# LSTM with a conditioned low-rank layer: h's columns as (batch, part), the projection tile with a value's four addends as neighbours

### What is the reference?

```
# x: (8, 512, 512), D = 512
x = x + low_rank_layer(x, cond)            # two 512x512 products, GELU, rank-8 terms per sample
xW = einsum('ntd,dg->ntg', x, Wx) + b      # g = 4*512: gates i, f, o, g
def step(carry, xw_t):                     # 512 steps in sequence
    prev_h, prev_c = carry
    a = xw_t + prev_h @ Wh
    i, f, o = sigmoid(a[:, :3 * 512]) in three parts;  g = tanh(a[:, 3 * 512:])
    next_c = f * prev_c + i * g
    next_h = o * tanh(next_c)
x = x + (all next_h)
```

### Which lines change?

The 32 columns of `h` go from (part, batch) to (batch, part). The transpose therefore delivers a sample's four columns next to each other. The tile `xw` goes from [half, time, gate x chunk x batch] to [half, gate x chunk, batch, time], with 20 time slots innermost, so that the four addends of a sum are four neighbouring words (16 bytes), and the next value's begin 80 bytes further. Writes of `h` and its remainders now step by 4 words from sample to sample (before: 8 neighbouring words), and the bias addition writes `xw` with a step of 20 words. The matmuls are the same.

```diff
-        xw = [sb(f"xw{i}", [P, 2, BT + LEAD, SLOT_W]) for i in range(2)]
-        stages = [xw[i][:].rearrange("p h t g -> p (h t g)")[:, 0:GATES * D] for i in range(2)]
+        xw = [sb(f"xw{i}", [P, 2, GATES * HC, B, BT + LEAD]) for i in range(2)]
+        stages = [xw[i][:].rearrange("p h k b t -> p (h k b t)")[:, 0:GATES * D] for i in range(2)]
...
-            lo = (part + 1) * B
-            return [tile[:, HC * nh:HC * nh + HC, lo:lo + B] for nh in pair]
-
-        h2, rest1, rest2 = (halves(h_sb, part) for part in range(PARTS))
+            of_part = tile.rearrange("p k (b q) -> p q k b", b=B)[:, part + 1]
+            return [of_part[:, HC * nh:HC * nh + HC] for nh in pair]
+
+        h2, rest1, rest2 = (halves(h_sb[:], part) for part in range(PARTS))
         h2_hi, rest1_hi = (halves(h_bits[:, :, :, 1], part) for part in range(PARTS - 1))
+
+        h_all = h_sb[:].rearrange("p k (b q) -> p q k b", b=B)[:, 1]
...
-                        dst = xw[par][:, nh, LEAD:, g * HG:g * HG + HG].rearrange("p t (c b) -> p c t b", b=B)
+                        dst = xw[par][:, nh, g * HC:g * HC + HC, :, LEAD:].rearrange("p c b t -> p c t b")
...
-                dst = xw[par][:, nh, s:s + LEAD].rearrange("p q (k b) -> p k q b", b=B)
-                nc.vector.transpose(dst, ps_rec[nh][:, 0:GATES * HU]).then_inc(turn_done[nh], 1)
+                nc.vector.transpose(xw[par][:, nh, :, :, s:s + LEAD], ps_rec[nh][:, 0:GATES * HU]).then_inc(turn_done[nh], 1)
...
-                src = xw[par][:, nh, s + 1:s + 1 + LEAD].rearrange("p q g -> p g q")
-                nc.vector.tensor_reduce(inputs[nh], src, AX.X, ALU.add).then_inc(inputs_done[nh], 1)
+                nc.vector.tensor_reduce(inputs[nh].rearrange("p (k b) -> p k b", b=B),
+                                        xw[par][:, nh, :, :, s + 1:s + 1 + LEAD], AX.X, ALU.add).then_inc(inputs_done[nh], 1)
...
-                stt(y_t[par][:, :, s * B:s * B + B], h_sb[:, :, B:2 * B], 0.5, x1_t[par][:, :, s * B:s * B + B],
+                stt(y_t[par][:, :, s * B:s * B + B], h_all, 0.5, x1_t[par][:, :, s * B:s * B + B],
```

### What did one profiled run look like?

One profiled execution on the slowest core, in us unless ns is written; L12 is line 12 of the kernel. 1 busy time (PEld: TensorE's weight loads), 2 busy tenths in 40 slices (PEclk: granted clock), 3 DMA queues, 4 the chain that ended last, 5 costly groups with the idle time before them and its releaser, 6 DMA issues. The chain is left out here.

```text
span 2676.6 us, 125786 instructions
## 1 busy us (share of the span) xinstructions
PE 2443.3 (91%) x57089; PEld 2112.3 (79%) x57089; DVE 1990.6 (74%) x8168; ACT 532.3 (20%) x2115; POOL 33.3 (1%) x12
## 2 busy tenths in 40 slices
PE   5689999999999999999999999999999999999996
PEld 2368888888888888888888888888888888888875
DVE  2147777777777777777777777777777777777776
ACT  2211122122112212211221121122112112211211
POOL 2200000000000000000000000000000000000000
PEclk8899999999999999999999999999999999999999
DMA  9910000000000000000000000000000000000000
GB/s 305 317 71 6 8 11 11 11 11 11 8 7 11 11 11 11 11 7 7 11 11 11 11 11 7 7 11 11 11 11 11 8 6 11 11 11 11 7 7 6
DMA packets 55665, 70.16 MB, mean 26 GB/s; under 512 B 11397, under 2 KB 44369, under 8 KB 54105
## 3 DMA queue, kind: packets, MB, share of 16 engines
q1 hardware_dynamic: 50056, 51.44, 6.3%
q10 hardware_dynamic: 5072, 10.67, 1.7%
HBM read 53.69 MB, written 8.39 MB: 23 GB/s over the span
## 5 line engine op out<-in xcount | busy, mean ns | idle before, releaser
L525 PE MATMUL ps_rec<-wh_parts,h_sb 128*32 128x256 bf16 x49152 | 1445.2, 274 | 161.0 <-DVE h_sb L745 153.3
L525 PEld LDWEIGHTS ps_rec<-wh_parts,h_sb 128*32 128x32 bf16 x49152 | 1222.3, 97 | 337.3 <-DVE h_sb L745 258.4
L714 DVE STREAM_TRANSPOSE xw<-ps_rec 128x256 f32<-128x256 f32 x1024 | 453.6, 443 | 284.7 <-PE ps_rec L525 284.7
L720 DVE TENSOR_REDUCE w_sb<-xw 128x64 f32<-128x256 f32 x1024 | 611.3, 597 | 17.6
L375 ACT ACTIVATE gates<-w_sb 128x64 f32<-128x64 f32 x1024 | 262.6, 256 | 1553.5 <-DVE w_sb L720 1553.5
L505 PE MATMUL ps_prep<-pool_region,wx_sb 128*128 128x128 f32 x4096 | 531.9, 282 | 0.9 <-DVE pool_region L699 0.9
L505 PEld LDWEIGHTS ps_prep<-pool_region,wx_sb 128*128 128x128 f32 x4096 | 478.4, 191 | 60.3 <-issue 60.0
L378 ACT ACTIVATE w_sb<-gates 128x16 f32<-128x16 f32 x1024 | 220.8, 216 | 477.8 <-DVE gates L731 477.8
L736 DVE SCALAR_TENSOR_TENSOR h_sb<-gates,w_sb 128x16 f32<-128x16 f32 x1024 | 173.5, 169 | 144.1 <-ACT w_sb L378 144.1
L726 DVE SCALAR_TENSOR_TENSOR w_sb<-gates 128x32 f32<-128x32 f32 x1024 | 196.2, 192 | 16.3
L741 DVE TENSOR_TENSOR h_sb<-h_sb 128x16 f32<-128x16 f32 x1024 | 179.0, 175 | 35.1
(11 more groups left out here) (96 smaller groups left out, 588.7 us busy)
## 6 DMA issues: line engine op xcount, KB each, us to landing
w_sb<-in_L_cond_W_dram SPq DMA_DIRECT2D x16, 2048.0 KB, 26.7
x_sb<-in_x_dram SPq DMA_DIRECT2D x512, 16.0 KB
out_dram<-w_sb SPq DMA_DIRECT2D x512, 16.0 KB
xw<-in_L_cond_Wh_dram ACTq DMA_DIRECT2D x16, 256.0 KB, 12.4
xw<-in_L_cond_Wx_dram ACTq DMA_DIRECT2D x16, 256.0 KB, 10.3
pool_region<-in_L_cond_W_dram SPq DMA_DIRECT2D x1, 1024.0 KB, 5.7
wx_sb<-in_L_cond_base_up_dram ACTq DMA_DIRECT2D x1, 1024.0 KB, 14.7
down_sb<-in_L_cond_base_down_dram ACTq DMA_DIRECT2D x4, 256.0 KB, 23.8
```

What stands on the lines that cost most here:

```text
L525: last = nc_mm(ps_rec[nh][GROUP * j:GROUP * j + GROUP, 0:GATES * HU], h_bits[:, c, :, 1], rhs[:, :, u0:u0 + HU], start=(first and w == 0), ...
L714: nc.vector.transpose(dst, ps_rec[nh][:, 0:GATES * HU]).then_inc(turn_done[nh], 1)
L720: nc.vector.tensor_reduce(inputs[nh], src, AX.X, ALU.add).then_inc(inputs_done[nh], 1)
```

### How long did it take before?

| | value |
|---|---|
| median of 3 runs | 2677.02 us (2675.12 to 2678.97) |
| the profiled execution, its time / its span | 2678.44 / 2676.6 us |
| PE, PEld, DVE, ACT busy | 91%, 79%, 74%, 20% |
| granted clock of TensorE, mean | 0.99 (1.00 within the steps) |
| window 1302.42 to 1307.29, one step | 4.87 us, PE 4.58 busy, DVE 3.54 busy |
| L714, transpose of a bank, 256 values a lane, x1024 | 443 ns, idle before 284.7 us, ended by PE |
| L726 / L731, products / cell, x1024 each | 192 / 175 ns |
| L736 / L741 / L745, h and its two remainders, 16 values, x1024 each | 169 / 175 / 171 ns |
| L764, h added to the output, 32 values, x512 | 183 ns |
| L707, bias added to a projection, 256 values, x256 | 417 ns |
| L375 / L378, tanh of gates / of the cell, x1024 each | 256 / 216 ns |
| L679, transpose of x, 512 values, x32 | 711 ns |

### What was expected?

The prediction took a loop through VectorE, containing both sums, to bound the steps. It gained 0.0875 us x 512 = 45 us and lost 11 us to the bias addition: 2677 - 45 + 11 = 2643 us, range 2600 to 2682.

### Faster or slower?

The kernel now needs 3.9% less time.

The kernel after took 2572.37 us (median of 4 runs, 2571.41 to 2572.96), the one before 2677.97 us; the ratio is 0.9607, 95% interval 0.959 to 0.9624. That is 105.6 us less, where 34 were forecast, and outside the forecast range of 2600 to 2682. The profiled execution's span fell from 2676.6 to 2570.8 us at practically the same granted clock (0.990 and 0.991).

The account below looks back on a forecast made before the run.

Parts of the forecast that it names:

- A sum gets 0.15 us shorter: VectorE's two sums a step: about 440 ns expected with runs of four instead of 597 ns, 0.15 us less for each.
- The first sum (half 0) is worth about 0.1 us a step: Second transpose only about 0.05 us earlier because of bank 1; with earlier gate tanh, products and cell about 0.1 us earlier.
- Both together are worth 0.20 us: Second sum ends 0.25 us earlier, but h then waits for the cell's tanh; together about 0.20 us a step.
- The loop that the prediction followed: Through VectorE: bank 0 complete, transpose, sum, transpose, products, cell, sum, h, remainders, then TensorE again.
- Up to six longer small operations in a row give back 0.1 us a step: Operations stepping by four words, before half 1 of h is ready: 10 to 25 ns more each, 0.1 us back.
- the 10 to 25 ns forecast: Estimated extra time of a small operation on 16 values, read and written with steps of four words.
- The four steps with 8 units gain at most 0.05 us: Steps with 16 matmuls between two rows of 96: TensorE already runs without idle time, so at most 0.05 us gained.
- The bias addition costs 11 us, once in 16 steps: Writes stepping by 20 words: 417 ns grows by 200 to 400; where it meets x's transpose, 32 x 0.35 = 11 us lost.
- the 12 other steps of a block: The 12 of 16 steps without 8 units: 0.1 us gained in each, after the small operations' cost.

### Why the prediction found the direction and missed the size

The main cause of the measured gain is the order in which the two sums of a step read their 256 words. With four neighbouring words to a sum instead of four words 256 bytes apart the sum takes 416 instead of 597 ns, and that alone, in the kernel before, gave 130.1 us (2547.4 against 2677.55 us). The rest of the change took back 25 us: h's columns in the order (batch, part) cost 20.3 us, measured by putting them back in the kernel after (2552.1 us), and the bias addition's scattered writes 5.4 us, measured in the same way (2567.0 us). 130.1 - 20.3 - 5.4 = 104.4, of 105.6 measured.

- **A sum gets 0.15 us shorter: slightly low.** It was expected at 440 ns and took 416, 0.18 us less.
- **The first sum (half 0) is worth about 0.1 us a step, as the transpose after it waits for TensorE's second PSUM bank: right.** With the order of neighbours in this sum alone the kernel before took 2628.1 us, 0.094 us a step less, and that transpose began only 0.02 us earlier, counted from the first.
- **Both together are worth 0.20 us, as h of half 0 then waits for the tanh of the cell: this step failed.** Both together gave 0.275 us a step. h did begin as soon as that tanh was there, but h of half 0 was not what held up TensorE. The loop that the prediction followed left one instruction out: VectorE's instructions run in the program's order, and between the two remainders of half 0, both of which TensorE needs, stand the products of half 1. They wait for ScalarE's tanh of half 1's gates, which waits for the second sum. Before the change that tanh ended at 1306.93, the products began at 1306.95, and the second remainder only behind them, at 1307.07, though the first had ended at 1306.92. Along this way nothing caps the gain: with the second sum alone in the new order its 0.18 us less became 0.176 us a step, and the kernel before took 2590.5 us.
- **Up to six longer small operations in a row give back 0.1 us a step: twice too much.** Each grew by 14 to 17 ns through the new order alone, inside the 10 to 25 ns forecast, but the kernel before with h's order alone took only 0.049 us a step more (25.4 us). The first two of the six, h of half 0 and its first remainder, lie in the shadow of the same tanh of half 1's gates: the products of half 1 began 0.40 us after h, as before. It is the same error a second time, with the opposite sign on each side of the sum: a delay on the way to those products was counted, and a gain on the way that sets them was not.
- **The four steps with 8 units gain at most 0.05 us: too low.** They took 4.77, 4.71, 4.72 and 4.77 us instead of 4.87, and gained 0.10 to 0.15 us. The absence of idle time was read as a bound. A row of matmuls lasts to the modelled end of its last: 16 of them took 2.05 us in the record at 282 ns each, so they began about 0.12 us apart, and the last was drawn about 0.16 us longer than the gap to a next one. A wait of this size vanishes in it. Before, the 96 matmuls began 0.06 us after the recorded end of such a row (1263.28 to 1263.34); in the kernel after they began 0.07 us before it (1165.84 to 1165.77). That these steps were not bound by TensorE showed in the profile before: they were as long as those with 6 or 7 units, 4.87 us. In the kernel after they are longer than their neighbours (4.64 us). The two of 4.71 and 4.72 us were as long in every kernel with the second sum shortened, whatever else differed: there TensorE does bound them. The other two still fell to 4.74 us with h's order put back.
- **The bias addition costs 11 us, once in 16 steps, where it meets the transpose of x: the place right, the size half.** It grew by 187 ns where 350 had been taken, and put back it gave 5.4 us. In the kernel before, this first step of a block was already the longest (5.02 us against 4.87). With the sums' order alone it fell to 4.57 us, so it gave 0.44 us where an ordinary step gave 0.275.

In us: the 12 other steps of a block gained 0.233 us on average, all costs included, instead of 0.1 (51 us of the difference; in an ordinary step 0.075 us of it come from the two sums and 0.05 from the small operations). The four with 8 units gained 0.124 instead of 0.05 (9.5 us). The forecast took another 11 us off for the bias addition, whose measured cost the 0.233 us contain already. That is the 71 us between 105 and 34. The right direction was no luck; the size missed because of the two steps around the products of half 1 and, less, the one on 8 units.

### What carries over to other kernels?

Where an engine's instructions run in the program's order, as VectorE's did here, write beside each operation of the loop what it waited for, other engines' operations included, and follow the way back from the last one: a shorter operation is worth what its own consumers were waiting for, and an intermediate result that arrives early proves nothing about the way through the instruction queued before the next. To see whether an engine bounds a kind of step, compare the lengths of steps with more and less of its work, not the idle column. And before turning all layouts for one fast reader, price the new patterns of the writers: here the reader's gain was 130 us, and 25 of it were paid back by two writers.

### What did the runs show of the hardware?

- VectorE's sum over words 256 bytes apart took (597 - 416) / 256 = 0.71 ns a word more than over runs of four. It took the same 416 ns whether the runs followed one another directly or lay 80 bytes apart. The Trainium skill, in "Vector Engine (DVE) Microarchitecture Reference", section 5.2, gives, for another instruction, 1.73 ns a column for one source hopping 4 KiB at each element, and 1.054 for runs of two or more adjacent words. An estimate of the surcharge from these two is 0.68 ns, and this trace agrees with its 0.71, at a hop of 256 bytes.
- The bias addition's writes with steps of 20 words (before: runs of 8) cost (604 - 417) / 256 = 0.73 ns a word more. The same table of the Trainium skill has 2.50 ns a column for writes that step by 24 words, an estimated 1.45 more than its 1.054 for neighbouring ones. At 20 words this trace shows half of that surcharge, and the measurement decides.
- A run of four words may begin at an odd word: the sums showed no difference between steps (0.42 us in both kinds). The transpose's writes did show one: about 0.47 us in every other step of the kernel after, 0.45 in those between. In the source the start moves by one word a step, and the longer ones are those that begin at an odd word of the tile (odd `s`); where the tile itself begins was not looked at.
- Operations on only 16 values a lane with steps of 4 words grew by 14 to 17 ns through that order alone (176, 175 and 172 to 190, 192 and 186 in the kernel after; 169, 175 and 171 to 184, 192 and 186 in the kernel before), about 1 ns a value. Most of their 170 ns doesn't depend on the number of values: an operation on 32 values took 183 ns before the change, so an estimate is 0.9 ns a value and some 155 ns fixed. The scattered pattern adds to that and does not hide in it. Another 7 ns of h's growth (169 to 176) came with the shorter sums alone; why was not shown.
